# The last layer of a twelve-layer decoder: its expert choice, its mask and its store rewritten

## The chip, the cores and the metric

One core of one Trainium2 chip runs the kernel; the seven others have nothing to do. The time is device microseconds of that core for the whole program, the median of the runs. Engines are named as in the profile: PE is TensorE, PEld its weight load, DVE VectorE, ACT ScalarE, POOL GpSimd, SP SyncE.

## The reference

The input is x, 8 sequences of 256 tokens with 128 features (2048 tokens in all), and 12 layers are added to it in turn, each on the layer-normalized x: four times an attention, a cross-attention and a feed-forward part. The change touches only the last of them, L3f:

```python
def _L3_ffn_ref(x, router_w, router_b, weights1, bias1, weights2, bias2):
    x_flat = x.reshape(-1, d)                       # 2048 x 128
    logits = x_flat @ router_w.T + router_b         # 32 experts
    routed_idx = jnp.argmax(logits, axis=-1)
    def expert_mlp(w1, b1, w2, b2):                 # 128 -> 32 -> 128
        h = jax.nn.relu(x_flat @ w1 + b1)
        return jax.nn.relu(h @ w2 + b2)
    y_all = jax.vmap(expert_mlp)(weights1, bias1, weights2, bias2)
    out_flat = y_all[routed_idx, jnp.arange(n)]
    ...
x = x + _L3_ffn_ref(_layernorm(x, axis=-1), ...)
```

Every token goes through exactly one expert, the one with the largest logit (the first of equals).

## The kernel before

x stays in SBUF for the whole program, as x_sb: 16 tiles of 128 tokens by 128 features. `decoder` calls one function for each layer; each opens its own tensors, semaphores and program blocks, and at the end of a block all engines meet. A last block of `decoder` (line 3586) stores x_sb with one DMA of 1 MB.

L3f is `ffn_argmax_experts`. It first calls `normalize_all`, a block of its own: VectorE takes the statistics of 16 tiles (line 1693), aggregates them (1696), adds epsilon (1698); GpSimd raises to the power of minus a half, 16 columns in one instruction (1707); VectorE subtracts and multiplies tile by tile (1701); TensorE transposes each tile (1713), and ScalarE copies four tiles at a time to xT (1720).

Then comes a second block. SP issues six weight loads (1781), GpSimd zeroes the two transposed choices ohT and ohTb (1786, 1787), and TensorE waits for all of that. It makes the logits of all 16 tiles in one PSUM bank (1845; an f32 product is recorded as two passes). VectorE finds the largest in six instructions over 128 x 512 (1793 to 1807): add the bias, maximum, equal to it, times a falling rank, maximum, equal. TensorE turns the one-hot choice (1852), and ScalarE copies each bank twice, as f32 (1828) and as bf16 (1829).

The loop runs over 4 blocks of 512 tokens, in each over 8 chunks of 4 experts (128 hidden features). For a chunk TensorE multiplies w_1 with the block's xT (1860) and expert_rows, a bf16 table of 128 rows that spreads a choice over the 32 features of its expert, with the bf16 choice (1863). ScalarE applies bias and relu (1834) to `hid`, VectorE multiplies with the mask from PSUM (1815) to `hid_m`, and TensorE adds w_2's product into the block's output (1870), which the chosen expert's bias began (b_2 times ohT, 1867). `hid`, `hid_m` and their PSUM banks are two deep. At the end of a block ScalarE takes the output's relu (1838), TensorE turns it back (1875), and VectorE adds it to x_sb (1819). The order of the work is that of the code: each engine runs its instructions in order and waits on semaphores, and on TensorE the w_1 product of chunk c stands ahead of w_2's of chunk c-1:

```python
wait_step(pe, h_masked, blk, max(0, c - 1))
pe.matmul(ps[:, c % 2, :], w_1[:, c * P:(c + 1) * P], xT[:, tokens], ...)
pe.matmul(ps[:, 2 + c % 2, :], const["expert_rows"][:, c, :], ohTb[:, tokens], ...)
...
wait_step(pe, h_masked, blk, c)
pe.matmul(ps[:, 4, :], w_2[:, c - 1, :], hid_m[:, (c - 1) % 2, :], ...)
```

## Time and profile before

| what | value |
|---|---|
| median of 3 runs | 3031.93 us (3031.45 to 3037.83) |
| the profiled execution | 3041.98 us, its span 3040.2 us |
| mean granted TensorE clock | 0.855 of full speed |
| PE busy | 2343.6 us (77%) |
| DVE busy | 1591.8 us (52%) |
| ACT busy | 1306.2 us (43%) |
| POOL busy | 733.9 us (24%) |
| L3f and the store: from 2916.99 to the end | 123.2 us (4.1%) |

The shares are means over twelve layers with different limits. Times in the trace are microseconds from the start of the span. The granted clock is a share of 2.4 GHz: 0.50 is 1.2 GHz. A busy time of TensorE contains a modelled end, so a cadence is read from starts.

### The profile page before, as it was taken

The numbers are of one execution on the slowest core, as the hardware profiler recorded it, in microseconds if no ns is written. First come the engines' busy times: TensorE is split into PE (matmuls) and PEld (weight loads), VectorE is DVE, ScalarE is ACT, GpSimd is POOL, SyncE is SP. The second block draws the span as 40 slices with busy tenths as digits, with TensorE's granted clock in tenths as the row PEclk, the third lists the DMA queues.
The fourth block names the chain that finished last, engine by engine and source line by source line (L and its number), as shares of the span: only waits on it lengthen the run. The fifth ranks groups of instructions, "written<-read, shape, count | busy, mean of one in ns | idle before, by whom it ended". The sixth has DMA issues, their size and how long they took to land. (4 is left out here: it accounts for less than half of the span.)

```text
span 3040.2 us, 49300 instructions
## 1 busy us (share of the span) xinstructions
PE 2343.6 (77%) x16205; PEld 1537.5 (51%) x16238; DVE 1591.8 (52%) x4931; ACT 1306.2 (43%) x3187; POOL 733.9 (24%) x1035
## 2 busy tenths in 40 slices
PE   5858984658787389882659999778739995899958
PEld 4624442634454144441546777457727773455533
DVE  4747762135556477743215555453337773777623
ACT  3615551134544044554315666432216563355522
POOL 0132213143333322200553332124231112222000
PEclk9969996868887578895779999889969998799969
DMA  1032213210000122202350000225410001322100
GB/s 60 2 82 85 82 57 142 46 55 28 15 29 15 47 85 76 75 26 70 83 117 1 1 1 1 77 63 151 129 49 2 2 1 34 102 76 76 37 16 14
DMA packets 130875, 160.29 MB, mean 53 GB/s; under 512 B 22581, under 2 KB 93109, under 8 KB 129477
## 3 DMA queue, kind: packets, MB, share of 16 engines
q1 hardware_dynamic: 116008, 132.90, 14.4%
q0 software_dynamic: 12016, 23.19, 3.0%
q8 instruction: 126, 2.06, 0.3%
q10 hardware_dynamic: 2624, 1.31, 0.3%
q14 instruction: 101, 0.83, 0.1%
HBM read 120.77 MB, written 36.68 MB: 52 GB/s over the span
## 5 line engine op out<-in xcount | busy, mean ns | idle before, releaser
L651 DVE CUSTOM_DVE_ANT_0 L3x_ps_ring<-L3x_ps_ring,L3x_mask_q 128x512 f32<-128x512 f32 x256 | 174.0, 708 | 72.3 <-PE L3x_ps_ring L886 70.0
L654 DVE TENSOR_REDUCE L1x_mx<-L1x_ps_ring 128x1 f32<-128x512 f32 x256 | 166.8, 686 | 78.1 <-PE L1x_ps_ring L886 77.4
L654 DVE TENSOR_REDUCE L0x_mx<-L0x_ps_ring 128x1 f32<-128x512 f32 x256 | 166.5, 686 | 76.8 <-PE L0x_ps_ring L886 76.1
L781 ACT ACTIVATE L3x_p_ring<-L3x_ps_t 128x1024 f32<-128x1024 f32 x128 | 131.0, 1024 | 144.7 <-PE L3x_ps_t L923 144.4
L781 ACT ACTIVATE L1x_p_ring<-L1x_ps_t 128x1024 f32<-128x1024 f32 x128 | 130.3, 1025 | 128.1 <-PE L1x_ps_t L916 127.3
L781 ACT ACTIVATE L0x_p_ring<-L0x_ps_t 128x1024 f32<-128x1024 f32 x128 | 130.3, 1025 | 103.8 <-PE L0x_ps_t L916 103.4
L1299 ACT ACTIVATE L2a_probs<-L2a_ps_s,L2a_top 128x256 f32<-128x256 f32 x256 | 117.8, 472 | 95.0 <-DVE L2a_top L1249 94.1
L886 PE MATMUL L1x_ps_ring<-L1x_k_stack,L1x_q_stack 72*128 72x512 bf16 x256 | 106.9, 444 | 29.0 <-DVE L1x_mx L654 15.5
L916 PE MATMUL L3x_ps_t<-L3x_q_stack,L3x_k_stack 75*128 75x256 bf16 x512 | 123.8, 278 | 5.5 <-ACT L3x_p_ring L781 5.4
L886 PE MATMUL L0x_ps_ring<-L0x_k_stack,L0x_q_stack 72*128 72x512 bf16 x256 | 101.8, 423 | 29.7 <-DVE L0x_mx L654 16.3
L923 PE MATMUL L3x_ps_t<-L3x_mask_k,const_ident_bf 128*128 128x256 bf16 x512 | 123.6, 278 | 0.0
L1299 ACT ACTIVATE L3a_probs<-L3a_ps_s,L3a_top 128x128 f32<-128x128 f32 (+1 forms) x256 | 104.0, 422 | 38.3 <-DVE L3a_top L1245 36.2
L886 PE MATMUL L3x_ps_ring<-L3x_k_stack,L3x_q_stack 72*128 72x512 bf16 x256 | 97.4, 412 | 21.3 <-DMA L3x_k_stack<-L3x_k_dram 11.8
L1249 DVE TENSOR_REDUCE L2a_top<-L2a_ps_s 128x2 f32<-128x512 f32 x128 | 82.2, 684 | 19.7 <-PE L2a_ps_s L1378 19.7
L916 PE MATMUL L1x_ps_t<-L1x_q_stack,L1x_k_stack 75*128 75x256 bf16 x512 | 86.6, 297 | 5.6 <-ACT L1x_p_ring L781 5.6
L1245 DVE CUSTOM_DVE_ANT_0 L3a_ps_s<-L3a_ps_s,const_causal_min 128x128 f32<-128x128 f32 (+1 forms) x256 | 83.9, 390 | 11.8 <-PE L3a_ps_s L1378 11.7
L956 PE MATMUL L1x_ps_o<-L1x_p_ring,L1x_v 128*32 128x256 f32 x1024 | 82.8, 450 | 9.2 <-ACT L1x_p_ring L781 5.5
L1196 POOL TENSOR_TENSOR L2a_qT<-L2a_turned 128x256 f32<-128x256 f32 x64 | 47.1, 736 | 173.6 <-DVE L2a_turned L1232 171.0
L1190 POOL COPY L3a_wide<-L3a_inverse 128x128 f32<-128x128 f32 x128 | 33.8, 293 | 225.2 <-DVE L3a_inverse L1262 225.2
L916 PE MATMUL L0x_ps_t<-L0x_q_stack,L0x_k_stack 75*128 75x256 bf16 x512 | 82.0, 286 | 5.6 <-ACT L0x_p_ring L781 5.6
L956 PE MATMUL L0x_ps_o<-L0x_p_ring,L0x_v 128*32 128x256 f32 x1024 | 75.4, 417 | 6.5 <-ACT L0x_oT L788 2.5
L2098 DVE TENSOR_TENSOR L2f_hid<-L2f_gated,L2f_ps 128x256 f32<-128x256 f32 (+1 forms) x93 | 38.8, 420 | 74.8 <-ACT L2f_gated L2143 74.8
(682 smaller groups left out, 6147.7 us busy)
## 6 DMA issues: line engine op xcount, KB each, us to landing
L0x_k_stack<-L0x_k_dram SPq DMA_DIRECT2D x96, 96.0 KB
L1x_k_stack<-L1x_k_dram SPq DMA_DIRECT2D x96, 96.0 KB
L3x_k_stack<-L3x_k_dram SPq DMA_DIRECT2D x96, 96.0 KB
L0f_w<-L0f_in_w SPq DMA_DIRECT2D x32, 256.0 KB, 6.1
L1a_rk_wide<-L1a_rk_dram SPq DMA_DIRECT2D x8, 1024.0 KB, 4.7
L1f_w<-L1f_in_w SPq DMA_DIRECT2D x32, 256.0 KB, 3.3
L0x_q_stack<-L0x_q_dram SPq DMA_DIRECT2D x96, 48.0 KB
L1x_q_stack<-L1x_q_dram SPq DMA_DIRECT2D x96, 48.0 KB
```

The source lines that it names most:

```text
L651: dve.tensor_tensor_reduce(bank, bank, mask_q[:, qt, :], 1.0, 2 * MASKED, ALU.add, ALU.max, accum_out=mx[:, qt, h:h + 1]).then_inc(took_se ...
L654: dve.tensor_reduce(mx[:, qt, h:h + 1], bank, AX, ALU.max).then_inc(took_sem(n), 1)
L781: act.activation(pr, pt, ACT.Exp, scale=scale).then_inc(exp_done.sem, 1)
L886: last = pe.matmul(out, queries[:, t * P:(t + 1) * P], keys[:, 0:seen_keys], start=True, stop=small or not masked)
L916: last = pe.matmul(out, keys[:, t * P:(t + 1) * P], queries[:, q0:q0 + nq], start=True, stop=small and not masked)
L923: last = pe.matmul(out, const["ident_bf"][:], mask_k[:, par if mask_each else 0, t, q0:q0 + nq], start=False, stop=True)
L956: last = pe.matmul(outputs(g, par)[rows, 0, q0:q0 + nq], val, prob, start=(i == 0), stop=(i == len(pieces) - 1), skip_group_check=True)
L1196: pool.tensor_tensor(dst, part[:, 0, :], part[:, 1, :], ALU.add).then_inc(rotated, 1)
L1245: last = dve.tensor_tensor_reduce(span, span, const["causal_min"][:, S - keys_of(t):S], 1.0, -2 * MASKED, ALU.add, ALU.min, accum_out=top[ ...
L1249: dve.tensor_reduce(top[:, slot, j, :], bank.rearrange("p (t k) -> p t k", t=QT), AX, ALU.min).then_inc(top_done, 1)
L1299: last = act.activation(probs[:, n % P_RING, t, 0:keys_of(t)], ps_s[:, n % s_banks, S * t:S * t + keys_of(t)], ACT.Exp, scale=-1.0, bias=t ...
L2098: dve.tensor_tensor(hid[0:rows, n % 2, i, :], gated[0:rows, m % H_RING, :], h_bank(m)[0:rows, TILE:2 * TILE], ALU.mult).then_inc(h_out, 1)
```

## The change

L3f is written anew as one block with its own normalization:

- The statistics, the power and the subtractions go in two halves of 8 tiles. The two loads of the router are issued first, then the four of the experts, all at the layer's start.
- The logits lie in two banks, one for each half of the tiles; the router's products for the first half stand between the transposes of tiles 0 to 11 and of tiles 12 to 15. The choice is made for each half, in six instructions over 128 x 256.
- `ohT` has 32 rows and is not zeroed; the bf16 choice is gone. VectorE makes `barred` from ohT: (choice - 1) x 1e30, in bf16, 32 rows. expert_rows (32 rows of it) times barred is added into the bank of w_1's product, so that the hidden features of the other experts lie at -1e30 and the relu makes them zero. The multiply on VectorE and `hid_m` are gone.
- The hidden banks and `hid` are a ring of four; w_2's product comes two chunks behind w_1's, across block borders. `yT` and the output bank are double; block b is turned back behind chunk 5 of block b + 1. The loops are written out instead of `Fori`.
- Choice turns 2 and 3 stand inside block 0, behind chunks 1 and 3.
- SP stores each block's four tiles (256 KB) once they are added; the block at the end of `decoder` is left out, and the semaphores are cleared after the stores.

The diff, cut to its core (the parts left out are declarations and the old code quoted above):

```diff
@@ -1739,15 +1739,20 @@
...
+    N = NB * CH
+    LN_PART, H_RING, LAG = NT // 2, 4, 2
+    HALF = NT // 2
+    BARRED = 1e30
...
+        stats = sb("stats", [P, NT, 6])
+        mean_var = sb("mean_var", [P, NT, 2])
+        rstd = sb("rstd", [P, NT])
...
-        normalize_all(nc, x_sb, xn, xT, const, cfg["name"] + "ln_")
...
@@ -1755,125 +1760,209 @@
...
-        best = sb("best", [P, NT])
+        best = sb("best", [P, 2, NT])
...
-        ohT = sb("ohT", [P, NT * P])
-        ohTb = sb("ohTb", [P, NT * P], BF16)
-        hid = sb("hid", [P, 2, BANK])
-        hid_m = sb("hid_m", [P, 2, BANK])
-        yT = sb("yT", [P, BANK])
+        ohT = sb("ohT", [E, NT * P])
+        barred = sb("barred", [E, NT * P], BF16)
+        hid = sb("hid", [P, H_RING, BANK])
+        yT = sb("yT", [P, 2, BANK])
...
+        stat_steps, powered, normed, x_turned, x_copied = (sem(n) for n in ("stat_steps", "powered", "normed", "x_turned",
+                                                                            "x_copied"))
+        router_in, loaded = sem("router_in"), sem("loaded")
+        logit_full, route, oh_full, oh_out, bars_out = (sem(n) for n in ("logit_full", "route", "oh_full", "oh_out", "bars_out"))
+        h_full, h_out, h_read = sem("h_full"), sem("h_out"), sem("h_read")
+        y_out, t_full, x_done, stored = sem("y_out"), sem("t_full"), sem("x_done"), sem("stored")
+        loads = [(w_1[:], w["w_1"]), (b_1[:], w["b_1"]), (w_2[:], w["w_2"]), (b_2[:], w["b_2"])]
+        ROUTE = 6
+        h_bank = lambda m: ps[:, m % H_RING, :]
+        oh_bank = lambda blk: ps[0:E, 5 + 2 * (blk % 2), :]
+        y_bank = lambda blk: ps[:, 4 + 2 * (blk % 2), :]
+        t_bank = ps[:, 7, :]
+        logit_bank = lambda half: ps[:, 4 + 2 * half, 0:HALF * E].rearrange("p (t e) -> p t e", t=HALF)
         with nc.Block() as block:
...
             @block.sync
             def _(sp):
...
+                sp.dma_start(w_r[:], w["w_r"]).then_inc(router_in, 16)
+                sp.dma_start(b_r[:], w["b_r"].broadcast_to([P, E])).then_inc(router_in, 16)
...
+                if cfg["out"] is not None:
+                    for blk in range(NB):
+                        sp.wait_ge(x_done, blk + 1)
+                        tiles = slice(blk * TB, (blk + 1) * TB)
+                        sp.dma_start(cfg["out"].rearrange("b (t p) d -> p (b t) d", p=P)[:, tiles, :], x_sb[:, tiles, :]).then_inc(
+                            stored, 16)
+                    sp.wait_ge(stored, 16 * NB)
...
             @block.gpsimd
             def _(pool):
...
-                pool.memset(ohTb[:], 0.0)
-                pool.memset(ohT[:], 0.0).then_inc(zeroed, 1)
+                for n in range(NT // LN_PART):
+                    part = slice(n * LN_PART, (n + 1) * LN_PART)
+                    pool.wait_ge(stat_steps, (n + 1) * (2 * LN_PART + 1))
+                    pool.tensor_tensor(rstd[:, part], mean_var[:, part, 1], const["minus_half"][:, part], ALU.pow).then_inc(powered, 1)
...
             @block.vector
             def _(dve):
...
+                n_stat = 0
+                for n in range(NT // LN_PART):
+                    part = range(n * LN_PART, (n + 1) * LN_PART)
+                    for t in part:
+                        dve.bn_stats(stats[:, t, :], x_sb[:, t, :]).then_inc(stat_steps, 1)
+                    for i, t in enumerate(part):
+                        dve.wait_ge(stat_steps, n_stat + i + 1)
+                        dve.bn_aggr(mean_var[:, t, :], stats[:, t, :]).then_inc(stat_steps, 1)
+                    dve.wait_ge(stat_steps, n_stat + 2 * LN_PART)
+                    dve.tensor_scalar(mean_var[:, part.start:part.stop, 1], mean_var[:, part.start:part.stop, 1], EPS, None,
+                                      ALU.add).then_inc(stat_steps, 1)
+                    n_stat += 2 * LN_PART + 1
+                for t in range(NT):
+                    if t % LN_PART == 0:
+                        dve.wait_ge(powered, t // LN_PART + 1)
+                    dve.tensor_scalar(xn[:, t, :], x_sb[:, t, :], mean_var[:, t, 0:1], rstd[:, t:t + 1], ALU.subtract,
+                                      ALU.mult).then_inc(normed, 1)
+
+                def by_expert(a):
+                    return a.rearrange("p (a e) -> p a e", a=1).broadcast_to([P, HALF, E])
+
+                def choose(half):
+                    tiles = slice(half * HALF, (half + 1) * HALF)
+                    spread = lambda a: a.rearrange("p (t a) -> p t a", a=1).broadcast_to([P, HALF, E])
+                    done = half * ROUTE
+                    dve.wait_ge(logit_full, half + 1)
+                    dve.tensor_tensor(logits[:, tiles], logit_bank(half), by_expert(b_r[:]),
+                                      ALU.add).then_inc(route, 1)
+                    dve.wait_ge(route, done + 1)
+                    dve.tensor_reduce(best[:, 0, tiles], logits[:, tiles], AX, ALU.max).then_inc(route, 1)
+                    dve.wait_ge(route, done + 2)
+                    dve.tensor_tensor(logits[:, tiles], logits[:, tiles], spread(best[:, 0, tiles]), ALU.is_equal).then_inc(route, 1)
+                    dve.wait_ge(route, done + 3)
+                    dve.tensor_tensor(logits[:, tiles], logits[:, tiles], by_expert(const["rank_down"][:, 0:E]), ALU.mult).then_inc(route, 1)
+                    dve.wait_ge(route, done + 4)
+                    dve.tensor_reduce(best[:, 1, tiles], logits[:, tiles], AX, ALU.max).then_inc(route, 1)
+                    dve.wait_ge(route, done + 5)
+                    dve.tensor_tensor(onehot[:, tiles], logits[:, tiles], spread(best[:, 1, tiles]), ALU.is_equal).then_inc(route, 1)
+
+                def bars(blk):
+                    dve.wait_ge(oh_out, blk + 1)
+                    tokens = slice(blk * BANK, (blk + 1) * BANK)
+                    dve.tensor_scalar(barred[:, tokens], ohT[:, tokens], -1.0, BARRED, ALU.add, ALU.mult).then_inc(bars_out, 1)
+
+                dve.wait_ge(router_in, 32)
+                for half in range(2):
+                    choose(half)
+                    for blk in range(half * NB // 2, (half + 1) * NB // 2):
+                        bars(blk)
+                for blk in range(NB):
+                    dve.wait_ge(t_full, blk + 1)
+                    tiles = slice(blk * TB, (blk + 1) * TB)
+                    dve.tensor_tensor(x_sb[:, tiles, :], x_sb[:, tiles, :], t_bank.rearrange("p (t d) -> p t d", t=TB), ALU.add).then_inc(
+                        x_done, 1)
...
             @block.scalar
             def _(act):
...
-                    act.activation(ohT[0:E, c * BANK:(c + 1) * BANK], ps[0:E, 4 + c % 2, :], ACT.Copy).then_inc(oh_out, 1)
-                    act.activation(ohTb[0:E, c * BANK:(c + 1) * BANK], ps[0:E, 4 + c % 2, :], ACT.Copy).then_inc(oh_out, 1)
...
+                    act.wait_ge(x_turned, TB * (c + 1))
+                    act.activation(xT[:, c * BANK:(c + 1) * BANK], ps[:, c, :], ACT.Copy).then_inc(x_copied, 1)
+
+                def chosen(blk):
+                    act.wait_ge(oh_full, blk + 1)
+                    act.activation(ohT[:, blk * BANK:(blk + 1) * BANK], oh_bank(blk), ACT.Copy).then_inc(oh_out, 1)
+
+                chosen(0)
+                chosen(1)
+                act.wait_ge(loaded, 16 * len(loads))
+                for m in range(N):
+                    blk, c = divmod(m, CH)
+                    if blk == 0 and c in (1, 3):
+                        chosen(2 + c // 2)
+                    act.wait_ge(h_full, m + 1)
+                    if m >= H_RING:
+                        act.wait_ge(h_read, m - H_RING + 1)
+                    act.activation(hid[:, m % H_RING, :], h_bank(m), ACT.Relu, bias=b_1[:, c:c + 1]).then_inc(h_out, 1)
+                    done = (m - LAG - 2) // CH
+                    if done >= 0 and m - LAG - 2 == done * CH + CH - 1:
+                        act.wait_ge(h_read, (done + 1) * CH)
+                        if done >= 2:
+                            act.wait_ge(t_full, done - 1)
+                        act.activation(yT[:, done % 2, :], y_bank(done), ACT.Relu).then_inc(y_out, 1)
+                act.wait_ge(h_read, N)
+                act.wait_ge(t_full, NB - 2)
+                act.activation(yT[:, (NB - 1) % 2, :], y_bank(NB - 1), ACT.Relu).then_inc(y_out, 1)
...
             @block.tensor
             def _(pe):
...
+                def route_logits(c):
+                    pe.wait_ge(x_copied, c + 1)
+                    for t in range(4 * c, 4 * c + 4):
+                        last = pe.matmul(logit_bank(t // HALF)[:, t % HALF, :], xT[:, t * P:(t + 1) * P], w_r[:], start=True, stop=True)
+                    return last
+
+                def turn_choice(blk):
+                    pe.wait_ge(route, ROUTE * (blk * TB // HALF + 1))
+                    if blk >= 2:
+                        pe.wait_ge(oh_out, blk - 1)
+                    for a in range(TB):
+                        last = pe.transpose(oh_bank(blk)[:, a * P:(a + 1) * P], onehot[:, blk * TB + a, :], const["ident"][:])
+                    last.then_inc(oh_full, 1)
+
+                def hidden(m):
+                    blk, c = divmod(m, CH)
+                    tokens = slice(blk * BANK, (blk + 1) * BANK)
+                    if m >= H_RING:
+                        pe.wait_ge(h_out, m - H_RING + 1)
+                    pe.matmul(h_bank(m), w_1[:, c * P:(c + 1) * P], xT[:, tokens], start=True, stop=False)
+                    if c == 0:
+                        pe.wait_ge(bars_out, blk + 1)
+                    pe.matmul(h_bank(m), const["expert_rows"][0:E, c, :], barred[:, tokens], start=False, stop=True).then_inc(h_full, 1)
+
+                def down(m):
+                    blk, c = divmod(m, CH)
+                    if c == 0:
+                        if blk >= 2:
+                            pe.wait_ge(y_out, blk - 1)
+                        pe.wait_ge(oh_out, blk + 1)
+                        pe.matmul(y_bank(blk), b_2[0:E, :], ohT[:, blk * BANK:(blk + 1) * BANK], start=True, stop=False)
+                    pe.wait_ge(h_out, m + 1)
+                    pe.matmul(y_bank(blk), w_2[:, c, :], hid[:, m % H_RING, :], start=False, stop=(c == CH - 1)).then_inc(h_read, 1)
+
+                def turn_back(blk):
+                    pe.wait_ge(y_out, blk + 1)
+                    if blk >= 1:
+                        pe.wait_ge(x_done, blk)
+                    else:
+                        pe.wait_ge(oh_out, NB)
+                    for a in range(TB):
+                        last = pe.transpose(t_bank[:, a * P:(a + 1) * P], yT[:, blk % 2, a * P:(a + 1) * P], const["ident"][:])
+                    last.then_inc(t_full, 1)
+
+                pe.wait_ge(router_in, 32)
+                for c in range(NB):
+                    for t in range(TB * c, TB * (c + 1)):
+                        pe.wait_ge(normed, t + 1)
+                        pe.transpose(ps[:, c, (t % TB) * P:(t % TB + 1) * P], xn[:, t, :], const["ident"][:]).then_inc(x_turned, 1)
+                    if c == 2:
+                        route_logits(0)
+                        route_logits(1).then_inc(logit_full, 1)
+                route_logits(2)
+                route_logits(3).then_inc(logit_full, 1)
+                pe.wait_ge(loaded, 16 * len(loads))
+                turn_choice(0)
+                turn_choice(1)
+                for m in range(N):
+                    hidden(m)
+                    if m == 1:
+                        turn_choice(2)
+                    if m == 3:
+                        turn_choice(3)
+                    if m >= LAG:
+                        down(m - LAG)
+                    if m >= CH + LAG + 3 and (m - LAG - 3) % CH == 0:
+                        turn_back((m - LAG - 3) // CH - 1)
+                for m in range(N - LAG, N):
+                    down(m)
+                turn_back(NB - 1)
...
@@ -3572,13 +3661,15 @@
...
-                steps[name](nc, x_sb, const, layers[name], {"name": name + "_", "pool_dma": pool_dma})
+                steps[name](nc, x_sb, const, layers[name], {"name": name + "_", "pool_dma": pool_dma, "out": out if name == ORDER[-1] else None})
...
+        if ORDER[-1] == "L3f":
+            return
...
             @block.sync
...
```

## Rows read from the trace of the kernel before

**Rows 1.** Stretches: from:to, length, busy PE, PEld, DVE, ACT, POOL; PEclk, DMA share, GB/s
```profile
2916.90:2930.40 13.50, 4.32 (x16) 2.91 (x16) 8.62 (x49) 2.39 (x4) 2.91 (x1) 0.50 0.00 1
2930.40:2938.30 7.90, 0.00 (x0) 0.00 (x0) 0.00 (x0) 0.00 (x0) 3.54 (x2) 0.50 0.53 146
2938.30:2945.40 7.10, 7.04 (x32) 6.90 (x32) 0.00 (x0) 0.00 (x0) 0.00 (x0) 0.50 0.00 0
2945.40:2949.80 4.40, 0.00 (x0) 0.00 (x0) 4.14 (x6) 0.00 (x0) 0.00 (x0) 0.50 0.00 0
...
2955.50:2976.50 21.00, 19.59 (x41) 8.13 (x42) 5.51 (x8) 6.09 (x9) 0.00 (x0) 0.86 0.00 1
2976.50:2995.20 18.70, 17.41 (x46) 7.53 (x47) 6.20 (x9) 6.09 (x9) 0.00 (x0) 1.00 0.00 0
...
3034.70:3040.20 5.50, 0.00 (x0) 0.00 (x0) 0.00 (x0) 0.00 (x0) 0.00 (x0) 0.68 0.65 191
```

**Rows 2.** Timeline of the normalization: start, us, engine, line, operation, [idle before <- releaser]
```profile
2916.99 3.19 DVE L1693 BATCH_NORM_STATS2 L3f_ln_stats<-x_sb 128x6 f32<-128x128 f32 x16 [0.98 <-PEq L78]
...
2921.53 2.91 POOL L1707 TENSOR_TENSOR L3f_ln_rstd<-L3f_ln_mean_var,const_minus_half 128x16 f32<-128x16 f32 x1 [97.16 <-DVE L3f_ln_mean_var L1698]
2924.48 4.19 DVE L1701 TENSOR_SCALAR L3f_xn<-x_sb,L3f_ln_mean_var,L3f_ln_rstd 128x128 f32<-128x128 f32 x16 [3.03 <-POOL L3f_ln_rstd L1707]
...
2924.88 4.32 PE L1713 MATMUL L3f_ln_ps_x<-const_ident,L3f_xn 128*128 128x128 f32 x16 [9.92 <-DVE L3f_xn L1701]
```

**Rows 3.** The chain of waits: a chunk, and the last block's end; start, us, what
```profile
2963.71 0.86 PE L3f_ps L1870 x2
2964.57 0.86 PE L3f_ps L1860 x2
2965.43 0.22 PE L3f_ps L1863
...
3030.57 1.14 PE L3f_ps L1870 x2
...
3031.81 0.60 ACT L3f_yT L1838
3032.46 0.67 PE L3f_ps L1875 x4
...
3033.27 0.69 DVE x_sb L1819
```

**Rows 4.** GpSimd's power over four columns in layer L1a, duration ns min/median/max
```profile
L3385 POOL TENSOR_TENSOR L1a_tail_rstd<-L1a_tail_mean_var,const_minus_half x8: 1017/1032/1035, 972.6 to 1015.0; 128x4 f32<-128x4 f32 x8
```

**Rows 5.** DMA issues of the layer: size, median us from issue to landing
```profile
L3f_b_r<-L3f_in_b_r SPq DMA_DIRECT2D x1, 16.0 KB, 3.6
...
out<-x_sb SPq DMA_DIRECT2D x1, 1024.0 KB, 5.1
```

**Rows 6.** Timeline: eight choice turns, the loop's first product, the store's issue
```profile
2949.83 1.89 PE L1852 MATMUL L3f_ps<-const_ident,L3f_onehot 128*32 128x128 f32 x8 [4.48 <-DVE L3f_onehot L1807]
...
2955.55 2.07 PE L1860 MATMUL L3f_ps<-L3f_xT,L3f_w 128*128 x2 [1.45 <-ACT L3f_ohTb L1829]
...
3034.71 0.39 SPq L3586 DMA_DIRECT2D out<-x_sb  x1
```

**Rows 7.** Stretches, columns as in rows 1: the first block's start, and layer L1a twice
```profile
2955.50:2961.50 6.00, 5.74 (x7) 2.40 (x9) 0.69 (x1) 0.69 (x2) 0.00 (x0) 0.50 0.00 0
...
866.00:871.00 5.00, 4.01 (x27) 2.65 (x28) 3.69 (x15) 4.99 (x10) 4.92 (x2) 1.00 0.00 0
911.00:916.00 5.00, 4.90 (x18) 2.60 (x19) 4.18 (x14) 4.97 (x12) 3.20 (x5) 0.50 0.00 0
```

**Rows 8.** Timeline of TensorE in layer L1a: 32-row and 128-row products in turn
```profile
868.71 0.39 PE L2945 MATMUL L1a_ps_s<-const_max_rows,const_ones_bf 128*128 128x512 bf16 x1
869.03 1.13 PE L3280 MATMUL L1a_ps_s<-L1a_kT,L1a_qT 32*128 32x256 f32 x8
870.09 0.44 PE L3229 MATMUL L1a_ps_m<-const_ident,L1a_xn 128*128 128x128 f32 x2
```

More of the change, by code:

```diff
@@ L1767, in ffn_argmax_experts @@
-        logit_full, route, oh_full, oh_out = sem("logit_full"), sem("route"), sem("oh_full"), sem("oh_out")
-        h_full, h_relu = sem.step("h_full", CH), sem.step("h_relu", CH)
-        m_full, h_masked = sem.step("m_full", CH), sem.step("h_masked", CH)
-        y_full, y_relu = sem.step("y_full", CH), sem.step("y_relu", 1)
-        t_full, x_done = sem.step("t_full", 1), sem.step("x_done", 1)
-        loads = [(w_r[:], w["w_r"]), (b_r[:], w["b_r"].broadcast_to([P, E])), (w_1[:], w["w_1"]), (b_1[:], w["b_1"]),
-                 (w_2[:], w["w_2"]), (b_2[:], w["b_2"])]
@@ L1778, in _ @@
             def _(sp):
-                sem.start(sp)
+                sp.dma_start(w_r[:], w["w_r"]).then_inc(router_in, 16)
+                sp.dma_start(b_r[:], w["b_r"].broadcast_to([P, E])).then_inc(router_in, 16)
                 for dst, s in loads:
                     sp.dma_start(dst, s).then_inc(loaded, 16)
+                if cfg["out"] is not None:
[5 more added lines that the diff above has]
+                    sp.wait_ge(stored, 16 * NB)
@@ L1830, in _ @@
-                with act.Fori(0, NB) as blk:
-                    for c in range(CH):
-                        wait_step(act, h_full, blk, c + 1)
-                        wait_step(act, h_masked, blk, max(0, c - 1))
-                        act.activation(hid[:, c % 2, :], ps[:, c % 2, :], ACT.Relu, bias=b_1[:, c:c + 1]).then_inc(
-                            h_relu.sem, 1)
-                    wait_step(act, y_full, blk, CH)
-                    wait_step(act, t_full, blk, 0)
-                    act.activation(yT[:], ps[:, 4, :], ACT.Relu).then_inc(y_relu.sem, 1)
+                    act.wait_ge(x_turned, TB * (c + 1))
@@ L1840, in _ @@
+                act.wait_ge(h_read, N)
+                act.wait_ge(t_full, NB - 2)
+                act.activation(yT[:, (NB - 1) % 2, :], y_bank(NB - 1), ACT.Relu).then_inc(y_out, 1)
             @block.tensor
             def _(pe):
-                pe.wait_ge(loaded, LOADED)
-                pe.wait_ge(zeroed, 1)
-                for t in range(NT):
-                    last = pe.matmul(ps[:, 0, t * E:(t + 1) * E], xT[:, t * P:(t + 1) * P], w_r[:], start=True, stop=True)
-                last.then_inc(logit_full, 1)
@@ L1847, in _ @@
-                pe.wait_ge(route, 6)
-                for t in range(NT):
-                    if t >= 2 * TB:
-                        pe.wait_ge(oh_out, 2 * (t // TB - 1))
-                    pe.transpose(ps[0:E, 4 + t // TB % 2, (t % TB) * P:(t % TB + 1) * P], onehot[:, t, :],
-                                 const["ident"][:]).then_inc(oh_full, 1)
-                pe.wait_ge(oh_out, 2 * NB)
-                with pe.Fori(0, NB) as blk:
-                    tokens = bass.ds(blk * BANK, BANK)
-                    for c in range(CH + 1):
-                        if c < CH:
-                            wait_step(pe, h_masked, blk, max(0, c - 1))
-                            pe.matmul(ps[:, c % 2, :], w_1[:, c * P:(c + 1) * P], xT[:, tokens], start=True,
-                                      stop=True).then_inc(h_full.sem, 1)
-                            pe.matmul(ps[:, 2 + c % 2, :], const["expert_rows"][:, c, :], ohTb[:, tokens],
-                                      start=True, stop=True).then_inc(m_full.sem, 1)
-                        if c == 0:
-                            wait_step(pe, y_relu, blk, 0)
-                            pe.matmul(ps[:, 4, :], b_2[:], ohT[:, tokens], start=True, stop=False)
-                        if c >= 1:
-                            wait_step(pe, h_masked, blk, c)
-                            pe.matmul(ps[:, 4, :], w_2[:, c - 1, :], hid_m[:, (c - 1) % 2, :], start=False,
-                                      stop=(c == CH)).then_inc(y_full.sem, 1)
-                    wait_step(pe, y_relu, blk, 1)
-                    wait_step(pe, x_done, blk, 0)
-                    for t in range(TB):
-                        last = pe.transpose(ps[:, 6, t * P:(t + 1) * P], yT[:, t * P:(t + 1) * P], const["ident"][:])
-                    last.then_inc(t_full.sem, 1)
```

33 lines of the change are left out of this document (removed).

## The prediction

> **What bounds the kernel now.** The kernel is twelve layers in a row, and the change touches the last layer (L3f) and the store behind it, so I read only what follows the last add of layer L3x. The table of stretches [rows 1] comes first: 13.5 us of normalization, 7.9 us in which TensorE does nothing and the weights arrive, 7.1 us of router products, 4.4 us of VectorE alone, 5.7 us of turning the choice (between the rows), then four blocks of 21.0, 18.7, 18.6 and 18.6 us (the first two stand there), 2.3 us of the last turn and add, and 5.5 us of the store: 123.3 us in all. In the second block TensorE is busy 17.41 of 18.70 us, VectorE and ScalarE a third of it each, so the blocks belong to TensorE; everything ahead of them is a chain of single engines. The timeline of the normalization [rows 2] shows who waits for whom there. The chain of waits [rows 3] gives the clean cadence inside a block: two passes of the w_1 product 0.86, the mask product 0.22, two passes of w_2 0.86, together 1.93 us for each of 8 chunks; and at a block's end the fill and drain: the last w_2 pair 1.14, ScalarE's relu 0.60, four transposes 0.67, VectorE's add 0.69. A block is thus 8 x 1.93 = 15.4, 0.86 for the bias product (a guess by its shape, two passes as w_1's), about 0.6 for the transposes, and about 1.7 in which TensorE waits for the last mask multiply and relu.
>
> **The change, part by part.** All starts are held against the times of the trace.
>
> *Normalization in two halves, one block of the program.* VectorE's statistics need 4.5 us (2916.99 to 2921.5, where POOL takes over [rows 2]); a second epsilon add makes it 4.75, so they end at 2921.75. POOL's power takes 2.91 us for 16 columns [rows 2] and 1.03 for 4 [rows 4], that is 0.16 a column, so 1.66 for 8. The first one lies beside the second half's statistics, the second one (to 2923.5) beside the first eight subtractions (eight of 0.26, to 2923.9). The first subtraction starts at 2921.8 instead of 2924.5: 2.7 us. If POOL's cover were gone, each half would cost up to 1.7.
>
> *Loads.* SP issues six loads at the layer's start, about 2917, each 0.4 us apart. The router's bias landed 3.6 us after its issue [rows 5], so about 2921.4, ahead of the first transpose at 2922.15; the last weight, 5 us after its issue, at 2925. The 7.9 us stretch goes whole, with both memsets (3.54 on POOL) and the barrier ahead of it. Behind these loads nothing waits on SP but the stores, 90 us later.
>
> *Router.* TensorE: 12 transposes at VectorE's pace (3.1, to 2925.3), 16 router passes (half of 7.04 [rows 1], 3.5, to 2928.8), 4 transposes (0.9), 16 passes (3.5, to 2933.2), 8 choice transposes (1.8; eight took 1.89 with their end [rows 6]), to 2935.0. The first half's choice is six VectorE instructions on half the columns: at most the 4.14 us of the six whole ones [rows 1], so done by 2933.0, hidden by the other half's products. Bars of block 0 wait for ScalarE's copy (0.6) and cost some 0.6 on VectorE; the first w_1 product takes 1.7 at half clock, so they are free. The second half's choice starts behind bars 0 and 1, at 2936.3, and ends between 2939 (half price) and 2940.4 (whole price); its transposes stand behind chunk 1, which ends near 2939.7. I take nothing, with 0.7 us as the end. The bf16 copy of the choice goes. The loop starts at 2935.1, with 0.1 for a change of tile shape (below), against 2955.55 [rows 6]: 20.45 us.
>
> *The loop.* Chunk m's w_1 product waits for a relu four chunks back, w_2 for the relu two chunks back. A relu takes 0.68 (6.09 for nine [rows 1]) and VectorE's multiply is gone, so with 1.9 us a chunk nothing waits, and the 1.7 us at a block's end are covered except once. The passes: 32 x 1.93 = 61.8; four bias products 3.4; three turns back 1.8; two choice turns inside at half clock 2.2. The clock: TensorE had 0.50 until about 2961.5, six us into dense work [rows 7], and the 32 router passes before (7.04 us busy in 7.10) left it at 0.50 [rows 1]; so I let it rise again 6 us in and charge half of what is not priced cold yet, 2.4. Sum 71.6.
>
> *The mask as a 32-row product.* Before, expert_rows went in with 128 rows and cost 0.22. Now it and the choice have 32 rows. The nearest rows are layer L1a's [rows 8]: a 128-row bf16 product of 512 columns stands 0.32 us ahead of a 32-row one (868.71 to 869.03), against 0.22 ahead of a 128-row one [rows 3]: entering costs 0.10. Leaving: eight 32-row passes of 256 columns from 869.03 to the next 128-row pass at 870.09 are 1.06 us. Four pairs, each pair side by side in different rows, would be 4 x 0.215 = 0.86, leaving 0.20; but eight starts evenly spread by half a pass, 0.107, and 0.215 for the last, are 0.96, leaving 0.10. I take 0.10 to enter and 0.10 to leave, since the second reading fits the 1.13 that the row shows for eight (last start at 0.75). That is 0.20 a chunk, 6.4 us; the ends are nothing, and 0.31 a chunk, 9.9 us. The bias product, now 32 rows too, follows the mask product directly and changes no shape. Loop: 78.0 us, from 2935.1 to 3013.1. The Trainium skill, TensorEngine Tiling (Array Packing), Key Properties, says that a change of tiling mode drains the array; the extra 0.10 at 868.71 agrees. The skill's TensorE: Matmul & The Clock Gate, Why this matters for your kernels, says that a single matmul of 32 rows takes the time of one of 128, and by that alone the 6.4 us would be nothing.
>
> *End.* The last pair's drain 0.3, relu, transposes, add as in [rows 3], with hand-overs 2.45: last add ends at 3015.5, against 3033.96. The store in four: the three first lie under the loop. The whole 1 MB landed 5.1 us after its issue [rows 5], while the queues moved data for 0.65 x 5.5 = 3.6 us [rows 1]; so 1.5 fixed and 0.9 for a quarter, 2.4. The 0.75 us between add and issue [rows 3, 6] become 0.1 in front, and come back behind, since the semaphores are now cleared after the store; 0.4 more for the program's end, as before. End at 3019.15, against a span of 3040.2.
>
> **Sum.** The loop starts 20.45 us earlier. From there to the end of the last add it was 78.4 (2955.55 to 3033.96) and becomes 80.45 (78.0 and 2.45): 2.05 lost. A block goes from 18.6 to 8 x 2.13 + 0.86 + 0.6 = 18.5, so what the ring gives at the block ends (1.7) the shape changes take (1.6), and the two choice turns inside are left over. From the last add to the end it was 6.25 and becomes 3.65: 2.6 won. In all 21.0 us. Profiled execution 3041.98 to 3020.9; the median of the runs lies 10.05 below the profiled one, and I carry that difference over: 3031.93 to 3010.9. About 0.2% (6 us) is what a measurement can tell from no change.
>
> **Rivals.**
> *No price for 32 rows:* 6.4 us more, 3004.5. For it: chunk cadence has never been seen with a single 32-row product between, and the product is one long one. Against: the 0.10 of entering is read off directly. 0.17.
> *The clock rises earlier,* since TensorE is busy from 2922 almost without a break: each us of full clock ahead of 2941 gives 0.5; from 2929 on, 6 us, 3005. Against: 7 us of router passes did not lift it [rows 1]. 0.05.
> *Dearer chunks:* the f32 weight load of w_2 can't be hidden behind a 32-row pass, or the ring stalls: 0.33 us more a chunk, 10.6, 3021.5. Against: the eight passes from 869.03 load f32 weights as well, and their 1.06 us hold it. 0.12.
> *Slower:* the clock stays at or falls back to 1.2 GHz in the loop, because each shape change empties the array. Each us of stream then costs another. It decides once the loop spends 42 us more than my six at half clock (21.0 / 0.5); all the way, the streams double and it is 3075. For: layer L1a, with such changes, had 1.00 in one stretch and 0.50 in another [rows 7]. Against: there TensorE waited between bursts, here it waits for nothing. 0.04.
> *Nothing comes of it:* the head start is lost to a wait I have not seen (choice copies behind relus on ScalarE, say), within 6 us of before. 0.04.
>
> **How the numbers follow.** The forecast 3010.9 has 0.58. Its own bounds: 0.31 a chunk gives +3.5, the second choice +0.7, the clock's moment 1.5 either way: 3007 to 3016. To leave out no more than 2 in 10, I reach down over the free rows and some of the clock, to 3001, and up over half of the dearer chunks, to 3018. Faster by over 0.2%: 0.58 + 0.17 + 0.05 + 0.12, less a little: 0.91. Same 0.05, slower 0.04.
>
> **What would show it.** First subtraction at 2921.8 instead of 2924.5; no wait for a load; loop start near 2935; relu cadence 2.13 us a chunk at full clock (1.93: first rival; 2.45: third); no TensorE idle at block ends; 2.4 us from last issue to landing. A loop start behind 2940 or any repeated wait in the ring makes it wrong.

## The result and the profile after

The changed kernel took 3023.68 us, the median of 14 runs (3013.21 to 3033.97); 14 runs of the kernel before had a median of 3036.72 (3030.13 to 3049.51). The ratio is 0.9954, with a 95% interval of 0.9938 to 0.9971, so 9 to 19 us faster. The forecast was 3010.9 in a range of 3001 to 3018: the direction holds, the time lies outside the range, and the gain between the two medians, 13.0 us, is not quite two thirds of the 21 us forecast. The profiled execution took 3018.56 us, its span 3016.7.

The last layer begins with its statistics at 2915.59, so it and the store take 101.1 us, against 123.2 before: 22.1 less. The timeline of its head, in the order of [rows 2] and [rows 6]:

```profile
2915.59 1.64 DVE L1812 BATCH_NORM_STATS2 L3f_stats<-x_sb 128x6 f32<-128x128 f32 x8 [0.98 <-PEq L78]
...
2918.06 1.65 POOL L1804 TENSOR_TENSOR L3f_rstd<-L3f_mean_var,const_minus_half 128x8 f32<-128x8 f32 x1 [95.04 <-DVE L3f_mean_var L1817]
...
2920.18 4.19 DVE L1823 TENSOR_SCALAR L3f_xn<-x_sb,L3f_mean_var,L3f_rstd 128x128 f32<-128x128 f32 x16
...
2920.67 3.21 PE L1944 MATMUL L3f_ps<-const_ident,L3f_xn 128*128 128x128 f32 x12 [7.11 <-DVE L3f_xn L1823]
...
2931.10 1.89 PE L1907 MATMUL L3f_ps<-const_ident,L3f_onehot 128*32 128x128 f32 x8
...
2932.79 1.91 PE L1915 MATMUL L3f_ps<-L3f_xT,L3f_w 128*128 128x512 f32 x2
```

The power takes 1.65 us on 8 columns (1.66 forecast), the subtractions follow without a wait, and the loop starts 17.2 us after the first statistics instead of 38.6; 18.1 was forecast. No load is waited for: what TensorE waits for ahead of the loop is the first subtraction alone. In the trace of the kernel before, the router's products began here:

```profile
2938.31 7.04 PE L1845 MATMUL L3f_ps<-L3f_w_r,L3f_xT 128*128 128x32 f32 x32 [9.11 <-DMA L3f_b<-L3f_in_b]
```

With it the 21.4 us of the head come apart, by the starts in both traces. TensorE's first transpose comes 2.8 us sooner after the start of the statistics; the 9.1 us in which it waited for the second block, the memsets and the loads are gone; transposes and router products take 10.4 us instead of 11.4; the 4.5 us of VectorE's choice lie under the other half's products; and from the first choice turn to the loop it is 1.7 us instead of 5.7. Of these parts only the loads were later changed alone. The chain of waits inside a block, against [rows 3]:

```profile
2952.30 0.86 PE L3f_ps L1915 x2
2953.16 0.32 PE L3f_ps L1918
2953.47 1.06 PE L3f_ps L1928 x2
2954.53 0.86 PE L3f_ps L1915 x2
```

A chunk is 2.23 us instead of 1.93: the mask product holds 0.32 instead of 0.22, the w_2 pair 1.06 instead of 0.86. The same chunk by the starts of the timeline is 0.95 for the w_1 pair, 0.31 for the mask and 0.97 for the w_2 pair:

```profile
2952.14 1.02 PE L1915 MATMUL L3f_ps<-L3f_xT,L3f_w 128*128 128x512 f32 x2
2953.09 0.38 PE L1918 MATMUL L3f_ps<-L3f_barred,const_expert_rows 32*128 32x512 bf16 x1
2953.40 1.13 PE L1928 MATMUL L3f_ps<-L3f_hid,L3f_w 128*128 128x512 f32 x2
2954.37 1.02 PE L1915 MATMUL L3f_ps<-L3f_xT,L3f_w 128*128 128x512 f32 x2
```

The adds to x_sb show the blocks:

```profile
2967.02 0.69 DVE L1860 TENSOR_TENSOR x_sb<-x_sb,L3f_ps 128x512 f32<-128x512 f32 x1 [23.43 <-PE L3f_ps L1937]
2986.16 0.69 DVE L1860 TENSOR_TENSOR x_sb<-x_sb,L3f_ps 128x512 f32<-128x512 f32 x1 [18.46 <-PE L3f_ps L1937]
3005.31 0.69 DVE L1860 TENSOR_TENSOR x_sb<-x_sb,L3f_ps 128x512 f32<-128x512 f32 x1 [18.46 <-PE L3f_ps L1937]
3012.84 0.69 DVE L1860 TENSOR_TENSOR x_sb<-x_sb,L3f_ps 128x512 f32<-128x512 f32 x1 [6.84 <-PE L3f_ps L1937]
```

The first three lie 19.15 us apart; before, a block took 18.6 [rows 1]. TensorE never waits in them, and yet the new block is the longer one: 8 x 0.30 = 2.4 us more for its chunks is more than the 1.7 us that its end no longer costs. The stretches (columns as in [rows 1]) show the clock and a full TensorE:

```profile
2915.50:2932.80 17.30, 12.13 (x57) 10.96 (x58) 11.26 (x57) 2.97 (x5) 3.31 (x2) 0.50 0.23 67
...
2935.00:2936.00 1.00, 1.00 (x2) 0.50 (x2) 0.93 (x3) 0.66 (x1) 0.00 (x0) 0.50 0.00 0
2936.00:2937.00 1.00, 1.00 (x3) 0.09 (x1) 0.65 (x2) 0.03 (x1) 0.00 (x0) 0.84 0.00 0
...
2969.00:2987.00 18.00, 18.00 (x45) 6.33 (x43) 0.69 (x1) 5.29 (x8) 0.00 (x0) 1.00 0.03 9
```

The granted clock is 0.50 up to 2936 and 0.84 in the next us, so it rises 3.5 us into the loop, not 6. The last add ends at 3013.5 and the span at 3016.7; the last store took 2.3 us from issue to landing, against 5.1 for the single one before [rows 5]:

```profile
out<-x_sb SPq DMA_DIRECT2D x1, 256.0 KB, 2.3
```

### The profile page after: what moved, and what is told of

Its sections match the earlier page's. It is cut to its first block and busy times, and to the rows that moved or that the text cites. A ratio compares the mean times of both kernels' runs of the same rounds, so it can differ in the third digit from the quotient of the medians.

```text
span 3016.7 us, 49076 instructions
## 1 busy us (share of the span) xinstructions
PE 2350.8 (78%) x16238; PEld 1533.5 (51%) x16238; DVE 1569.7 (52%) x4910; ACT 1303.8 (43%) x3183; POOL 730.6 (24%) x1034
## 5 line engine op out<-in xcount | busy, mean ns | idle before, releaser
L1299 ACT ACTIVATE L3a_probs<-L3a_ps_s,L3a_top 128x128 f32<-128x128 f32 (+1 forms) x256 | 104.0, 422 | 38.3 <-DVE L3a_top L1245 36.2
```

The source lines that it names most:

```text
L1299: last = act.activation(probs[:, n % P_RING, t, 0:keys_of(t)], ps_s[:, n % s_banks, S * t:S * t + keys_of(t)], ACT.Exp, scale=-1.0, bias=t ...
```

## The experiments

Twelve more runs followed: the two kernels again, unedited, and eight variants. The length of the last layer, from its first statistics to the span's end, is read in each one's trace; it is a finer measure than the whole time, because everything ahead of it is the same code in all of them. Each variant has one trace, so a length below stands on one execution.

| kernel | begins at | loop starts | layer | whole program |
|---|---|---|---|---|
| before | 2916.99 | +38.6 | 123.2 | 3036.72, n 14 |
| before, again (b1) | 2929.46 | +38.3 | 119.9 | 3051.20, n 1 |
| before, again (b2) | 2926.37 | +38.5 | 122.9 | ratio 0.9994 (0.9977 to 1.001) |
| changed | 2915.59 | +17.2 | 101.1 | ratio 0.9954 (0.9938 to 0.9971) |
| changed, again (e1) | 2927.30 | +17.2 | 100.8 | ratio 0.9923 (0.9894 to 0.9952) |
| changed, again (r1) | 2927.28 | +17.2 | 100.8 | ratio 0.9926 (0.9906 to 0.9946) |
| before, early loads (e3) | 2914.66 | +34.4 | 117.5 | ratio 0.9984 (0.9965 to 1.0002) |
| mask of 128 rows (e2) | 2907.53 | +20.2 | 95.0 | ratio 0.9920 (0.9893 to 0.9948) |
| the same, filler products (e4) | 2904.20 | +24.0 | 98.7 | ratio 0.9918 (0.9886 to 0.9949) |
| mask of 128 rows, short memset (e5) | 2922.53 | +17.2 | 93.5 | 3017.83, n 1 |
| the same, choices first (e6) | 2905.20 | +17.2 | 93.2 | ratio 0.9900 (0.9876 to 0.9924) |
| ring of 2, one store (e7) | 2915.83 | +17.2 | 104.1 | 3021.70, n 1 |
| blocks flushed (e8) | 2932.95 | +17.2 | 103.7 | 3038.39, n 1 |
| spare memsets (e9) | 2922.48 | +20.2 | 103.8 | 3028.10, n 1 |

**Is the gain 13 us or 22?** The changed kernel and the kernel before ran again, unedited. A ratio in the table is to the runs of the kernel before beside it.

> The changed kernel once more. In its first profile the last layer, from its first statistics to the span's end, took 101.1 us against 123.2 before, 22.1 less, while the means of 14 runs each lay only 13.9 us apart. Theory S (scatter of the eleven unchanged layers, runs of one kernel lie up to 20 us apart): the last layer again takes 101 us within 1, and the gain over the kernel before in new runs moves toward 22. Theory U (the eleven layers are really slower by some 8 us in the changed program): the last layer takes 101 again, it begins later than at 2917, and the gain stays at 12 to 15. Theory V (the last layer itself varies, its clock now and then): it takes 105 or more in this profile.

> The kernel before once more, for a second profile. Theory S (scatter upstream): the last layer takes 123 us again within 1, wherever it begins; upstream may lie up to 10 us off 2917. Theory V (the last layer varies): it lies 3 us or more off 123.2.

> The kernel before against itself. Scatter theory: ratio 1 within its interval, and single runs 15 to 20 us apart; the layer 120 to 123 us, depending on whether the clock has risen before the loop's first product (b1) or six us into it (the first profile).

> The changed kernel a third time, to settle the size of the gain. The first 14 runs gave a ratio of 0.9954, seven others 0.9923. Layer theory (the last layer is all that changes: 101 against 120 to 123, so 19 to 22 us, a ratio of 0.9928 to 0.9938): 0.993 within 0.0015. Rival U (3 to 8 us are lost upstream in the changed program): 0.995 to 0.9965.

The changed layer is the same length each time, 100.8 to 101.1. The place where it begins is not: over fourteen traces it lies between 2904 and 2933, with the same eleven layers ahead of it. The changed kernel's layer begins at 2915.6, 2927.3 and 2927.3, the old one's at 2917.0, 2929.5 and 2926.4. So theory U has nothing for it in the traces: the changed program's eleven layers are not longer there. Theory V holds for the kernel before in part. In b1 the clock rose ahead of the loop:

```profile
2962.01 1.89 PE L1852 MATMUL L3f_ps<-const_ident,L3f_onehot 128*32 128x128 f32 x8 [4.48 <-DVE L3f_onehot L1807]
2964.28 1.89 PE L1852 MATMUL L3f_ps<-const_ident,L3f_onehot 128*32 128x128 f32 x8 [0.39 <-ACT L3f_ohTb L1829]
2967.73 1.12 PE L1860 MATMUL L3f_ps<-L3f_xT,L3f_w 128*128 x2 [1.56 <-ACT L3f_ohTb L1829]
```

and the stretch (columns as in [rows 1])

```profile
2966.00:2968.00 2.00, 0.44 (x3) 0.28 (x2) 0.00 (x0) 1.38 (x3) 0.00 (x0) 1.00 0.00 0
```

The first pair of w_1 takes 1.12 us there, against 2.07 in [rows 6], and the granted clock is 1.00 ahead of it. From the loop's start to the end of the last add b1 takes 75.5 us where the first profile took 78.4; that is most of the 3.3 us by which its layer is shorter. The layer's gain is thus 19 to 22 us. The two later ratios of the changed kernel fit that: 0.9926 and 0.9923 of 3037 us are 22 and 23 us less. Of all runs of the two kernels together, 74 and 27, the means are 3038.9 and 3020.5, with deviations of 6.3 and 8.0 us for a single run: 18.4 us apart, with a standard error of 1.7. The gap in the first 14 runs of each, 13.9 us between the means, is smaller than in both later rounds (19.4 and 22.8). The layer doesn't explain that, so I put it down to chance in the layers ahead; it is not shown, and a loss of a few us upstream in the changed program can't be excluded from these runs.

**What does the 32-row mask cost?** In e2 the mask and the bias products have 128 rows.

```diff
-        ohT = sb("ohT", [E, NT * P])
-        barred = sb("barred", [E, NT * P], BF16)
+        ohT = sb("ohT", [P, NT * P])
+        barred = sb("barred", [P, NT * P], BF16)
...
+                pool.memset(barred[:], 0.0)
+                pool.memset(ohT[:], 0.0).then_inc(zeroed, 1)
...
-                    pe.matmul(h_bank(m), const["expert_rows"][0:E, c, :], barred[:, tokens], ...
+                    pe.matmul(h_bank(m), const["expert_rows"][:, c, :], barred[:, tokens], ...
```

> The mask product and the bias product with 128 rows (zeros below row 32) instead of 32, all else as in the changed kernel; two memsets on GpSimd that nothing waits for. If the change of rows is what a chunk pays (2.23 us a chunk measured, 1.93 for its passes): 1.93 a chunk, the loop 32 x 0.30 = 9.6 us shorter, the last layer 91 to 92 us instead of 101.1. If a product of 32 rows costs what one of 128 does and the 0.30 is a wait of the ring: no change, 101.

The chunk came back to 1.93 (chain of waits of e2):

```profile
2945.21 0.86 PE L3f_ps L1918 x2
2946.07 0.21 PE L3f_ps L1921
2946.28 0.86 PE L3f_ps L1931 x2
2947.14 0.86 PE L3f_ps L1918 x2
```

The ring is the same in both, so the 0.30 us a chunk, 9.6 in all, come from the change of rows. From the loop's start to the end e2 takes 74.75 us, the changed kernel 83.9. But the layer is 95.0, not the 91 to 92 expected, because the loop started 3 us later. Two more kernels ask why.

```diff
# e5, against e2: bias product and ohT as in the changed kernel, and
+                pool.memset(barred[:].bitcast(F32), 0.0).then_inc(zeroed, 1)   # first on GpSimd
# e9, against the changed kernel, behind GpSimd's powers
+                pool.memset(spare[:, 0, :], 0.0)
+                pool.memset(spare[:, 1, :], 0.0)
```

> e2 again with less for GpSimd: the bias product stays at 32 rows (no memset of the f32 choice), and the bf16 bars are zeroed as 1024 f32 columns at the layer's start, under the statistics instead of under the subtractions. Port theory (the 3.6 us of memsets slowed VectorE's subtractions in e2, whose loop began 20.2 us after the first statistics against 17.2 in the changed kernel): the loop begins at 17.2 to 18, and the layer takes 91.5 to 93 us instead of 95.0; the four bias products pay a change of rows, about 0.3 each. Rival (the 3 us lay in something else, such as the wait for the zeroed tile): still about 20 and 94 or more.

> The changed kernel with two memsets of 128 x 2048 f32 on GpSimd, behind its powers, on a tensor that nobody reads or waits for. Port theory from e2: while GpSimd writes, VectorE's 16 subtractions stretch from 4.19 to about 7.1 us though nothing waits for the memsets, the loop begins about 20.2 us after the first statistics instead of 17.2, and the layer takes 104 us. Rival (in e2 it was the order of waits): 4.19, 17.2 and 101.

The timeline of e9, whose memsets nobody waits for:

```profile
2927.07 7.11 DVE L1826 TENSOR_SCALAR L3f_xn<-x_sb,L3f_mean_var,L3f_rstd 128x128 f32<-128x128 f32 x16
...
2928.85 1.94 POOL L1806 MEMSET L3f_spare<- 128x2048 f32 x1
2930.74 2.02 POOL L1807 MEMSET L3f_spare<- 128x2048 f32 x1
```

The subtractions take 7.11 us instead of 4.19, and the loop starts at +20.2, as in e2. In e5, with the short memset under the statistics, these keep their 1.65 us, the subtractions their 4.19, and the loop starts at +17.2. So the memsets beside the subtractions cost the 3 us, with and without somebody to wait for them. The Trainium skill, Advanced Engine Details and Errata, VectorE Performance Modes, says that VectorE's second SBUF port is shared with GpSimd, so that two-port VectorE instructions and GpSimd's block each other; the stretched subtractions agree, though no trace names the mode that they ran in. e5's layer is 93.5, a little above its range of 91.5 to 93: a block takes 17.15 us against 16.76 in e2, 0.4 more for a bias product of 32 rows between ones of 128, and TensorE waits 0.54 us for the second choice.

**What of the clock?** e4 adds products that nobody reads.

```diff
+                def keep_busy(times):
+                    for _ in range(times):
+                        pe.matmul(ps[:, 7, :], const["ones_bf"][:], ..., start=True, stop=True)
+                keep_busy(9)
...
+                        if t % 2 == 1:
+                            keep_busy(1)     # behind transposes, ahead of router products
```

> As e2, with bf16 products of 512 columns put into an unused bank ahead of and between the transposes and the router's products, so that TensorE is dense from the layer's start. If dense work lifts the clock ahead of the router: the router's passes halve, the filler takes up what they give, and the loop starts at 1.0 instead of spending 3.4 us at 0.50: 2 to 4 us less than e2 (88 to 90). If transposes and thin products let it fall again: as e2 or up to 4 us more.

Its layer is 3.7 us longer than e2's. The stretches of e4 (columns as in [rows 1]):

```profile
2910.00:2912.00 2.00, 1.11 (x7) 0.54 (x6) 2.00 (x5) 0.60 (x1) 2.00 (x2) 1.00 0.34 125
2912.00:2914.00 2.00, 0.65 (x3) 0.30 (x3) 2.00 (x4) 0.60 (x1) 2.00 (x2) 1.00 0.00 0
2914.00:2916.00 2.00, 1.39 (x5) 1.07 (x6) 1.89 (x7) 0.03 (x1) 0.47 (x1) 0.63 0.00 0
2916.00:2918.00 2.00, 2.00 (x10) 1.73 (x10) 0.00 (x0) 0.57 (x1) 0.00 (x0) 0.50 0.00 0
```

With the filler the clock was at 1.00 here, where e2's was at 0.50, and it fell again just as TensorE waited for the subtractions that the memsets of e2 held up; the router then ran at half speed with the filler on top. The kernel mixes two effects, so it says nothing on a filler over a head without gaps; that was not tried. The whole-program ratios of e2 and e4, 0.9920 and 0.9918, can't tell the two apart.

**Where do early loads, the ring, the borders and the store stand?**

```diff
# e3, against the kernel before: in normalize_all's SP
+                    for dst, s in early[0]:
+                        sp.dma_start(dst, s).then_inc(early[1], 16)
# e7, against the changed kernel
-    LN_PART, H_RING, LAG = NT // 2, 4, 2
+    LN_PART, H_RING, LAG = NT // 2, 2, 1
+                    sp.wait_ge(x_done, NB)
+                    sp.dma_start(cfg["out"].rearrange("b (t p) d -> p (b t) d", p=P), x_sb[:]).then_inc(stored, 16)
# e8, against the changed kernel: at a block's last chunk
+                    if m % CH == CH - 1:
+                        for q in range(m - LAG + 1, m + 1):
+                            down(q)
+                        turn_back(m // CH)
```

> The kernel before, with the six weight loads issued in the block of the normalization. Head theory: the wait for loads (2930.4 to 2938.3) shrinks to the two memsets, 3.6 us, so the last layer takes 123.2 - 4.3 = 119 us. Rival: the loads weren't what it waited for; 123.

> The changed kernel with a ring of two and w_2 one chunk behind w_1 (as before the change), and with one store of 1 MB at the end. Ring theory as I now hold it (the ring of four is not what carries the loop, since VectorE's multiply is gone and the relu of 0.69 us fits under a chunk's 1.28 us of w_1 and mask): a chunk still takes 2.23 us, no wait. Rival (the depth is needed): TensorE idles in each chunk, 2.3 us or more a chunk. Store: 5.1 us from issue to landing instead of 2.3, so the layer takes 101.0 + 2.8 = 103.8 us in all.

> The changed kernel with the pipeline emptied at every block's end: both late w_2 products, the relu and the turn follow before the next block's w_1. Theory from the prediction's sum: each of the three inner borders costs again what a block end cost before, 1.5 to 2 us of TensorE waiting for relu and drain, so the layer takes 101 + 5 = 106 us (105 to 107). Rival (the borders were not worth that, the gain is in the chunks): 101 to 102.

e3: the loop starts 4.15 us earlier, close to the 4.3 expected. TensorE now waits for the memset and no more for the load; from its table of waits (in all, times, longest):

```profile
PE L3f_ps L1846 <- POOL L3f_ohT L1788: 5.0, 1, 5.0
```

Its layer is 117.5 us, 5.7 less than the first profile's: 4.15 for the head, and 1.4 because its clock rose 3.1 us into the loop and not 6. e7: a chunk still takes 2.23 us with a ring of two, without a wait:

```profile
2952.11 0.38 PE L1915 MATMUL L3f_ps<-L3f_barred,const_expert_rows 32*128 32x512 bf16 x1
2952.42 1.12 PE L1925 MATMUL L3f_ps<-L3f_hid,L3f_w 128*128 128x512 f32 x2
2953.38 1.02 PE L1912 MATMUL L3f_ps<-L3f_xT,L3f_w 128*128 128x512 f32 x2
2954.34 0.39 PE L1915 MATMUL L3f_ps<-L3f_barred,const_expert_rows 32*128 32x512 bf16 x1
```

and the layer is 3.0 us longer than the changed kernel's, of which the single store is 2.8 (5.1 against 2.3). The depth of four is worth next to nothing here. e8 lies between its two theories, 105 to 107 and 101 to 102: the layer is 103.7, and a block takes 20.05 us against 19.15, 0.9 for each of three borders. A border of e8 in the chain of waits:

```profile
2968.37 2.79 PE L3f_ps L1925 x6
2971.16 0.02 issue
2971.18 0.61 ACT L3f_yT L1889
2971.79 0.04 issue
2971.83 0.66 PE L3f_ps L1934 x4
```

Only the output's relu is left between TensorE's products; before, a border also held the last chunk's relu and VectorE's multiply. So of the 1.7 us that a border cost, about half is gone in e8 as well, and running across borders removes the other 0.9. That the first half is the mask as a bar and the later w_2 is argued from this border, not tried by itself.

**A version that beats both.** e6 takes e5 and lets VectorE make both choices first.

```diff
-                    for blk in range(half * NB // 2, (half + 1) * NB // 2):
-                        bars(blk)
+                for blk in range(NB):
+                    bars(blk)
```

> As e5, and VectorE makes both halves' choices ahead of all bars, instead of bars 0 and 1 between them. Where the clock rose at the loop's start (e1, e2, e4) TensorE waited 0.4 to 1.6 us for the second choice behind chunk 1. Choice theory: no TensorE idle there, 0 to 1.5 us less than e5 (90 to 92). Rival (bars 0 become the late ones, since they now stand behind the second choice): a new wait ahead of the first mask product, the layer no shorter than e5. Whole program, if the layer is all that changes: 31 to 33 us under the kernel before.

The choice turn and the wait in front of it, first in e5, then in e6:

```profile
2943.69 0.61 PE L1909 MATMUL L3f_ps<-const_ident,L3f_onehot 128*32 128x128 f32 x4 [0.54 <-DVE L3f_onehot L1846]
...
2924.53 1.52 PE L1917 MATMUL L3f_ps<-L3f_xT,L3f_w 128*128 128x512 f32 x2 [0.22 <-DVE L3f_barred L1851]
...
2926.11 0.60 PE L1909 MATMUL L3f_ps<-const_ident,L3f_onehot 128*32 128x128 f32 x4
```

The wait for the choice is gone, and TensorE waits 0.22 us for the bars of block 0 instead. e6 is 0.3 us shorter than e5, though its clock rose 0.9 us later in the loop; at 93.2 us its layer misses the 90 to 92 expected. Its whole time is 0.9900 of the kernel before (0.9876 to 0.9924), 23 to 38 us less.

## Why the prediction was wrong, and what of it was right

- **The start of the loop** was forecast at 38.6 - 20.45 = 18.1 us after the statistics and lies at 17.2, 0.9 sooner: the first subtraction came 4.6 us after the statistics' start and not 4.8, each half of the router took 3.3 us and not 3.5, and the choice turns 1.7 with nothing for a change of shape, and not 1.9. The order of events was as forecast, as were the loads (nothing waits) and GpSimd's power under VectorE's work.
- **The loop** to the end of the last add was forecast at 80.45 us and took 80.74, out of misses that cancel. The term "0.10 to enter and 0.10 to leave" was too small: it is 0.10 to enter (w_1's start to the mask's is 0.95 us instead of 0.86), 0.10 behind the mask product, and another 0.10 between the two f32 passes that follow it (the w_2 pair takes 0.97 to the next start instead of 0.86, and its second pass starts 0.5 us behind the first instead of 0.43). 0.30 a chunk is what the text kept as its upper end, 3.2 us more than the sum took. [Rows 8] do not show the third part: behind the 32-row products stand two transposes there, not an f32 product of two passes. Against it, the clock rose 3.5 us into the loop instead of 6 (some 1.3 us), the two choice turns inside took 0.45 us each where 1.1 had been charged (1.3 us), and the three turns back 0.44 instead of 0.6 (0.5 us). The sentence that the ring gives at the block ends what the shape changes take came out worse than that: 19.15 us a block against 18.6.
- **The store** was forecast at 2.4 us and took 2.3; from the last add to the end 3.2 instead of 3.65.
- **The sum for the layer** was 21.0 us. It measured 22.1 against the same profile, and 19 to 22 over the repeated ones.
- **The step that failed** is the last one: "the median of the runs lies 10.05 below the profiled one, and I carry that difference over: 3031.93 to 3010.9". The median of three runs was taken as the kernel's time. 74 runs of the kernel before have a mean of 3038.9 and a deviation of 6.3 us, so three of them lay 7 us low; of three drawn from the 74, about one draw in thirteen has a median as low as that. The 12.8 us between forecast and result come apart like this: 7.0 for that base; 2.6 between 3038.9 - 21.0 = 3017.9 and the mean of 27 runs of the changed kernel, 3020.5; and 3.1 by which the median of the 14 runs above, 3023.7, lies over that mean. The last two are about what the scatter makes by itself (a standard error of 1.7 for the gap between the means, a deviation of 8.0 for a single run); that they are nothing else is not shown.
- **The range** failed with it. It was built from the costs of the change alone, 3001 to 3018, and held nothing for the scatter of the layers that the change doesn't touch, though the three runs and the profiled one, 3031 to 3042, already spread over 10 us. With the median of all 14 runs as the base, 3036.7, the same sum gives 3015.7, and the 3023.7 measured still lies above 3018.
- **The rivals.** That 32 rows have no price is refuted by e2 and by each chunk. The slow clock and the ring's stall did not occur, and the head start was not lost. The clock did rise earlier than forecast, but never ahead of the loop in the three traces of the changed kernel: 0.7, 2.3 and 3.5 us behind its start. The rival of dearer chunks had w_2's weight load behind the 32-row pass at 0.33 us; 0.10 does lie between the two passes of w_2, and whether the load or the change of rows makes it stays open. The wait for the second choice, priced at up to 0.7, was real where the clock rose early, as in e1, and absent in the first profile:

```profile
2948.44 0.61 PE L1907 MATMUL L3f_ps<-const_ident,L3f_onehot 128*32 128x128 f32 x4 [0.91 <-DVE L3f_onehot L1845]
```

The Trainium skill, TensorE: Matmul & The Clock Gate, Why this matters for your kernels, says that a single product of 32 rows takes as long as one of 128. The timelines agree for the product alone, 0.38 us each; e2 shows what comes on top here, 0.30 us a chunk for the change between them.

## What to carry over

Ahead of a loop that one engine fills, look for chains of single engines: there this rewrite won 21.4 us, while its loop lost 2.3 and its store won 3.1. Fewer rows in a product are not cheaper when its neighbours use all of them: a bar of 128 rows with zeros below, cleared beside nothing that it slows, makes the layer 7.5 us shorter still (e5). When a forecast must meet a median, take the scatter of the unchanged part into the range before anything else, and judge a change in one stage by that stage's length in several traces.

## What was not expected of the hardware

- A memset of GpSimd, waited for by nobody, stretched VectorE's subtractions beside it from 4.19 to 7.11 us; the statistics beside a memset kept their 1.65.
- In the changed kernel TensorE worked without a gap from 2920.67 on, on transposes, router products and choice turns, and the granted clock stayed at 0.50 until 2936.3, 3.5 us behind the loop's first product. In its two other traces the clock rose 0.7 and 2.3 us behind that product. In the kernel before it rose 6.0 and 5.6 us behind it, and in b1 1.8 us ahead of it, at the end of the choice turns. Nothing in these traces says what sets the moment.
- The same eleven layers ended anywhere from 2904 to 2933 us in fourteen traces.
